# The last tile of each batch mixed on GpSimd, and mixed rows loaded in two halves

**Trace summary.** How to read it: one execution, slowest core, us unless ns; L and a number is a source line. 1 busy time by engine, 2 the same in 40 slices (tenths; PEclk the granted TensorE clock), 3 DMA queues, 4 the chain that set the end, 5 groups by cost and what they waited for, 6 DMA issues and landing times. The chain is left out here.

```text
span 748.3 us, 13170 instructions
## 1 busy us (share of the span) xinstructions
PE 587.9 (79%) x4618; PEld 466.0 (62%) x4618; DVE 406.1 (54%) x1016; ACT 294.2 (39%) x688; POOL 297.5 (40%) x295
## 2 busy tenths in 40 slices
PE   3899859999715278898899889877589986999950
PEld 3788758889614145467556545744468875999950
DVE  5727914554355286665774546640682782444426
ACT  3353315555301014364552545444235331555530
POOL 6363587777426540100010000000146458777740
PEclk9789969999958557999999999998789996999985
DMA  8421123353238824640570364000043102333328
GB/s 245 142 87 49 32 85 106 106 179 106 72 107 273 189 40 120 161 62 25 198 119 2 108 173 64 1 2 2 28 152 90 48 11 71 105 103 103 108 95 306
DMA packets 49710, 76.17 MB, mean 102 GB/s; under 512 B 7312, under 2 KB 29520, under 8 KB 49616
## 3 DMA queue, kind: packets, MB, share of 16 engines
q1 hardware_dynamic: 38448, 47.93, 21.2%
q0 software_dynamic: 10688, 27.28, 14.4%
q10 hardware_dynamic: 512, 0.13, 0.1%
HBM read 46.28 MB, written 29.10 MB: 101 GB/s over the span
## 5 line engine op out<-in xcount | busy, mean ns | idle before, releaser
L1702 DVE TENSOR_REDUCE peak<-psum 128x1 f32<-128x512 f32 x224 | 95.7, 484 | 50.3 <-PE psum L1428 49.2
L1415 PE MATMUL psum<-kx,qx 63*128 63x256 f32 (+2 forms) x256 | 87.6, 425 | 26.2 <-DVE peak L1702 13.3
L1184 POOL DMA_DIRECT2D qx<-extended_qk x16 | 9.5, 594 | 178.6 <-DMA extended_qk<-qklo 155.6
L1428 PE MATMUL psum<-mask_b,ident_b 64*128 64x128 bf16 x1024 | 74.9, 231 | 0.0
L1415 PEld LDWEIGHTS psum<-kx,qx 63*128 63x128 f32 x256 | 42.6, 202 | 45.8 <-DVE peak L1702 22.2
L1328 ACT ACTIVATE probs<-psum 128x896 f32<-128x896 f32 x64 | 58.8, 919 | 29.6 <-PE psum L1428 29.6
L1463 PE MATMUL psum<-qx,kx 64*128 64x512 f32 (+1 forms) x128 | 54.9, 463 | 12.5 <-DMA qx<-neg_peak 4.4
L120 PE MATMUL psum<-a_eguhi,a_xnlo 128*128 x156 | 49.1, 357 | 3.1 <-issue 1.8
L120 PE MATMUL psum<-b_eguhi,b_xnlo 128*128 x156 | 49.1, 357 | 3.0 <-issue 1.5
L1428 PEld LDWEIGHTS psum<-mask_b,ident_b 64*128 64x128 bf16 x1024 | 38.2, 100 | 20.0 <-issue 9.5
L1550 PE MATMUL psum<-probs,vx 128*32 128x128 f32 (+3 forms) x512 | 42.7, 485 | 1.6 <-DVE peak L1702 1.0
(11 more groups left out here) (350 smaller groups left out, 1863.9 us busy)
## 6 DMA issues: line engine op xcount, KB each, us to landing
extended_qk<-qkhi SPq DMA_DIRECT2D x32, 256.0 KB, 4.6
kx<-extended_qk SPq DMA_DIRECT2D x16, 384.0 KB, 4.7
qx<-extended_qk POOLq DMA_DIRECT2D x16, 384.0 KB, 9.2
extended_qk<-qklo SPq DMA_DIRECT2D x16, 256.0 KB, 5.7
probs<-mixed SPq DMA_DIRECT2D x3, 1024.0 KB, 8.3
raw<-in_wg SPq DMA_DIRECT2D x16, 176.0 KB, 2.4
raw<-in_wu SPq DMA_DIRECT2D x16, 176.0 KB, 2.6
raw<-in_wd SPq DMA_DIRECT2D x16, 176.0 KB
```

What stands on the lines that cost most here:

```text
L1184: eng.dma_start(dst.bitcast(F32), extended_qk[b % 2, n, feats].rearrange("(h d) g c -> (d g) h c", d=HD))\
L1415: pe.matmul(psum[:, bank, col:col + keys], qx[q // 2 % 2][u][rows, j, i * P:(i + 1) * P], kx[q // 2 % 2][u][rows, j, 0:keys], start=col == ...
L1428: last[t] = pe.matmul(out, ident_b[half_of(t), h, :], mask_b[half_of(t), h, which, :], start=False, stop=h == 1, skip_group_check=True)
L1702: last = nc.vector.reduce_max(peak[:, at:at + 1], psum[:, ring[m % len(ring)], col:col + (i + 1) * P], AX_X)
```

**Timings so far.**

| what | value |
|---|---|
| median of 3 runs | 757.35 us (754.81 to 757.53) |
| profiled execution: time, span | 750.14 us, 748.3 us |
| VectorE busy | 406.1 us (54%) |
| TensorE busy (matmul) | 587.9 us (79%) |
| GpSimd busy | 297.5 us (40%) |
| VectorE in 735 to 749 us | 9.98 of 14.00 us; TensorE, ScalarE and GpSimd 0.00 |

**Task.**

```python
x = x + 0.5 * ffn(layernorm(x))          # layer a
x = x + attention(layernorm(x))
x = x + 0.5 * ffn(layernorm(x))          # layer b, same weights

def ffn(xf):                             # 2048 tokens, 8 experts, 2 chosen by each token
    scores = sigmoid(xf @ gate_w.T)
    topk_w, topk_idx = top_k(scores, 2)
    topk_w = topk_w / (topk_w.sum(-1) + 1e-20) * 2.5
    shared_out = silu(xf @ shared_wg.T) * (xf @ shared_wu.T) @ shared_wd.T
    picked = all_out[topk_idx, token]    # the outputs of the two chosen experts
    return shared_out + (topk_w[..., None] * picked).sum(axis=1)
```

**Change tried.**

`mix_tokens` is told how many tiles to mix. In layer b VectorE mixes three tiles of each batch. GpSimd mixes the fourth with four instructions: two tensor_scalar that multiply the two landed rows by their weights, in place, and two tensor_tensor that add them to x. In both layers each 1 MB load becomes two of 512 KB (tiles 0 and 1, tiles 2 and 3) with a semaphore each; VectorE waits for the second ahead of tile 2, GpSimd ahead of its tile. Each batch's store waits for both engines.

```diff
-def mix_tokens(dve, nc, tokens, both, weights, mixed_upto, mix_done, tokens_done):
+def mix_tokens(dve, nc, tokens, both, weights, mixed_upto, mix_done, tokens_done, tiles=TT, rest_loaded=None):
 
-    for i in range(TT):
+    for i in range(tiles):
+        if i == TT // 2 and rest_loaded is not None:
+            dve.wait_ge(rest_loaded, 16)
         nc.vector.scalar_tensor_tensor(tokens[:, i, :], both[:, i, 0:D], weights[:, 0, i:i + 1], tokens[:, i, :],
                                        ALU.mult, ALU.add).then_inc(mix_done, 1)
-    for i in range(TT):
+    for i in range(tiles):
         dve.wait_ge(mix_done, mixed_upto + i + 1)
...
                 for c in range(1 if first else NCH):
-                    sp.dma_start(landing_of(c).rearrange("p (a b) -> p a b", b=2 * D),
-                                 mixed[c * 2 * S:(c + 1) * 2 * S, :].rearrange("(i p w) d -> p i (w d)", p=P, w=2))\
-                        .then_inc(mixed_loaded[c], 16)
+                    for half in range(2):
+                        tiles = slice(half * TT // 2, (half + 1) * TT // 2)
+                        sp.dma_start(landing_of(c).rearrange("p (a b) -> p a b", b=2 * D)[:, tiles, :],
+                                     mixed[c * 2 * S:(c + 1) * 2 * S, :]
+                                     .rearrange("(i p w) d -> p i (w d)", p=P, w=2)[:, tiles, :])\
+                            .then_inc((mixed_loaded[c], rest_loaded[c])[half], 16)
                 if not first:
                     for c in range(1, NCH):
                         sp.wait_ge(tokens_done, c)
+                        sp.wait_ge(last_tiles_done, c)
                         sp.dma_start(out_rows[c - 1], x[:, (c - 1) * TT:c * TT, :]).then_inc(stored, 16)
...
                     sp.wait_ge(tokens_done, NCH)
+                    sp.wait_ge(last_tiles_done, NCH)
                     sp.dma_start(out_rows[NCH - 1], x[:, (NCH - 1) * TT:, :]).then_inc(stored, 16)
...
+                if not first:
+                    for c in range(NCH):
+                        i = TT - 1
+                        t = c * TT + i
+                        both = landing_of(c).rearrange("p (a b) -> p a b", b=2 * D)
+                        pool.wait_ge(rest_loaded[c], 16)
+                        pool.wait_ge(sum_done, NCH)
+                        for w in range(2):
+                            nc.gpsimd.tensor_scalar(both[:, i, w * D:(w + 1) * D], both[:, i, w * D:(w + 1) * D],
+                                                    weight[:, w, t:t + 1], None, ALU.mult).then_inc(last_tile_scaled, 1)
+                        pool.wait_ge(last_tile_scaled, 3 * c + 1)
+                        nc.gpsimd.tensor_tensor(x[:, t, :], x[:, t, :], both[:, i, 0:D], ALU.add).then_inc(last_tile_scaled, 1)
+                        pool.wait_ge(last_tile_scaled, 3 * c + 3)
+                        nc.gpsimd.tensor_tensor(x[:, t, :], x[:, t, :], both[:, i, D:2 * D], ALU.add)\
+                            .then_inc(last_tiles_done, 1)
...
                 for c in range(1 if first else NCH):
+                    tiles = TT if first else TT - 1
                     dve.wait_ge(mixed_loaded[c], 16)
                     dve.wait_ge(sum_done, NCH)
                     own = slice(c * TT, (c + 1) * TT)
                     mix_tokens(dve, nc, x[:, own, :], landing_of(c).rearrange("p (a b) -> p a b", b=2 * D),
-                               weight[:, :, own], c * TT, mix_done, tokens_done)
+                               weight[:, :, own], c * tiles, mix_done, tokens_done, tiles, rest_loaded[c])
```

More of the change, by code:

```diff
@@ L314, in ffn @@
         tokens_done = sem("tokens_done")
+        rest_loaded = [sem(f"rest_loaded{c}") for c in range(NCH)]
+        last_tile_scaled = sem("last_tile_scaled")
+        last_tiles_done = sem("last_tiles_done")
         stored = sem("stored")
```

**Outcome.** The kernel now needs 0.73% more time.

The changed kernel took 759.83 us (median of 20 runs, 754.5 to 764.94), and the kernel before took 753.3 us (20 runs, 750.95 to 760.09): ratio of the means 1.0073, 95% interval 1.0052 to 1.0095. That is slower by about 5.5 us in the means (759.46 against 753.92); the medians lie 6.5 us apart. The profiled execution of the changed kernel has a span of 757.7 us.

A forecast was written before the change was run, and what follows sets the result against it. VectorE was taken to bound the tail after the last TensorE work. There 18.8 us against 12.8 gave +6.0 us, the first layer's end about -0.5 us, sum +5.5 us: predicted 762.8 us, range 757 to 766.5.

The forecast's parts named there:

- Two engines that add up: Tail of the last layer: VectorE's 9.6 us and GpSimd's 12 add to 21.6, less overlaps 18.8 against 12.8, +6.0 us.
- the one of 1.27 us: A 128x128 VectorE instruction with two SBUF inputs beside GpSimd's tensor_tensor (61.85 to 63.16) took 1.27 us, its like 0.29.
- The other way that the prediction named: Tail: mixing hardly blocks GpSimd, both engines overlap, and with the earlier start about 756 us; no chance of its own given.
- GpSimd's price: Tail: GpSimd's 16 instructions at 0.7 to 0.75 us each, about 12 us in all.
- its start: Tail: GpSimd starts near 732.2, when the first batch has landed; side by side it would end near 745.0.
- The end of the span: Behind the last store: issued at 745.01, span end at 748.3 before; the sum held no term for this stretch.
- The halved loads: Two tiles begun before the second half lands: 0.8 us less in the tail, about -0.5 us at the first layer's end.

**Why the prediction was right or wrong.**

**The outcome and its main cause.** The change made the kernel slower by 0.73% (0.52 to 0.95%), about 5.5 us. The main cause is that it made GpSimd the engine that finishes last, and the profile shows what that costs in two parts. First, GpSimd's drain, the instruction that ends its queue's part of the program, lasts until 6.4 us behind GpSimd's last instruction, and so the span ends 3.3 us later than the last store alone would have it end. A single late memset on GpSimd, put into the kernel before, gave that by itself: 3.3 us in the profile, ratio 1.0064 (1.0033 to 1.0095). Second, the last store is issued 2.9 us later than with the halved loads alone (20.04 us behind the first load's issue, against 17.1). Of this 1.3 us is GpSimd's start: its tile lies in the half that lands second, so it begins 5.0 us behind the first load's issue, where VectorE, with the halved loads alone, begins after 3.7 us. The other 1.6 us is its stretch of work: 15.0 us for one tile of each batch beside VectorE, where VectorE alone takes 13.4 us for all four tiles. Against both stand the halved loads, which bring the last store 1.5 us nearer by themselves and shorten the end of layer a by some 1.5 us.

**The time: right, by luck.** Slower by 5.5 us was forecast (762.8 us, range 757 to 766.5), and the measured 759.83 us lies in the range. But nearly all of the forecast stood at the last store, which was to come 6.0 us later behind the first load and came 1.4 us later; and the 3.3 us that the drain added behind the store were not in the sum. That these errors offset each other is luck; step by step it went as follows.

**Two engines that add up: the mechanism right, the size wrong.** The prediction took it that VectorE's mixing instructions and GpSimd's block each other, so that 9.6 us of VectorE and 12 us of GpSimd become one line but for 2 us, and put +6.8 us on the end for that before the earlier start. The collision is real: with VectorE's addend in PSUM instead of SBUF, GpSimd's additions took 0.72 us instead of up to 0.83 and VectorE's mixing 0.48 us instead of up to 1.04. But it costs the end 1.6 us only: both engines together took 15.0 us from GpSimd's start, and GpSimd undisturbed 13.4. In the changed kernel's timeline:

```profile
740.92 1.03 POOL L553 TENSOR_SCALAR b_eguhi<-b_eguhi,weight 128x256 f32<-128x256 f32 x1
741.09 0.69 DVE L134 SCALAR_TENSOR_TENSOR x<-b_eguhi,weight,x 128x256 f32<-128x256 f32 x1
...
741.70 0.47 DVE L134 SCALAR_TENSOR_TENSOR x<-b_eguhi,weight,x 128x256 f32<-128x256 f32 x1
741.92 0.83 POOL L556 TENSOR_TENSOR x<-x,b_eguhi 128x256 f32<-128x256 f32 x1
742.10 0.94 DVE L130 SCALAR_TENSOR_TENSOR x<-b_egulo,weight,x 128x256 f32<-128x256 f32 x1
```

Beside GpSimd's tensor_tensor the mixing instruction took 0.94 us and ended 0.29 us behind it, just as the one of 1.27 us did that the prediction had read in layer a. Beside a tensor_scalar, with one wide input, the two shared more of their time: a mixing instruction that lay wholly within one took 0.69 us and ended 0.17 us ahead of it, the next began 0.25 us ahead of its end and took the usual 0.47 us, and the tensor_scalar took 1.03 us where it takes 0.92 undisturbed. The prediction had only seen the first case and carried it over to all 16 instructions; and VectorE had 8 instructions less to do than before, so most of what it lost cost nothing. The Trainium skill says of this, on the page "SBUF — State Buffer", section "Who interferes with whom", that a VectorE instruction with two SBUF inputs contends with a GpSimd instruction that reads SBUF. The trace agrees: up to 1.04 us with two, 0.476 us with one. The same page of the Trainium skill says in its section "Terms" that the two engines share a pair of ports, that one holds it for its whole instruction, and that the loser blocks fully. Beside a tensor_tensor the trace fits that (0.94 us, ended behind it); beside a tensor_scalar it doesn't (0.69 us within one of 1.03 us, ended ahead of it), and there the measurement decides. The other way that the prediction named, both engines overlapping with about 756 us, was nearer on this step, but had nothing of the drain either.

**GpSimd's price too low, and its start too early.** Each of its 16 instructions was put at 0.70 to 0.75 us, the tensor_scalar from one of half the width. Its tensor_tensor took 0.72 us undisturbed, its tensor_scalar 0.92, which makes 3.3 us per batch, where VectorE mixes all four tiles of a batch in 3.17 us. So GpSimd's quarter of the work takes as long as VectorE needs for the whole, even without any collision: 13.4 us from its first instruction, the same as VectorE alone with the halved loads (732.04 to 745.41). And the prediction let both engines begin together. With the collision taken away the last store still came 18.6 us behind the first load, 1.5 us later than with VectorE doing everything, and that 1.5 us is the start: GpSimd had to wait for its tile's half until 5.15 us behind the first load's issue, VectorE with the halved loads until 3.69. A tile of the first half for GpSimd was not tried.

**The end of the span: missed.** The prediction's sum left the end behind the last store's issue at the 3.3 us of before. It was 6.6 us. GpSimd's drain stood in the trace of the kernel before as well, 7.6 us long from 723.6, and was hidden: from its end to the landing of the last store there were another 16.7 us. Whoever moves work to an engine behind its last DMA has to look for it.

**The halved loads: right in direction, sized too small.** 0.8 us at layer b's end and 0.5 us at layer a's were forecast, for two tiles begun ahead of the second half. Alone, the halves gave 1.5 us at the end of layer b, and 1.7 us of hand-over at layer a. What was missed is that the second half lands earlier too: VectorE went on 5.0 us behind the first issue (202.84 to 207.88 at layer a), and the load in one piece took 5.8 us (205.02 to 210.81). About 0.6 us of layer a's gain is lost at once: from attention's first instruction to the mixing of batch 1 it is 17.2 us (216.55 to 233.79) and was 16.6 us (220.27 to 236.87).

**What stays open.** The stretches above sum to +3.8 us: -1.5 and +0.6 around layer a's end, -1.5, +2.9 and +3.3 at layer b's. The timing says 3.9 to 7.2 us. The middle of the kernel, where the programs don't differ, varied by more than that from profile to profile (503.6 us from attention's start to the last scatter in the kernel before, 510.5 in the same program with the memset, 512.0 in the changed one). There TensorE's granted clock was 0.89 of full speed on average in the first of these and 0.87 in the other two, a mix of its two levels (1.2 and 2.4 GHz), and TensorE was busy 414.4, 425.1 and 426.2 us. Over whole runs the granted clock had a median of 0.869 in the changed kernel (20 runs) and 0.876 in the kernel before (23 runs), and the runs of the kernel before are themselves mostly the shorter the higher it is (747.38 us at 0.889, 758.58 us at 0.87). The longer end of the changed kernel, at 0.5, lowers its mean a little by itself. So part of the rest may lie in the clock; why it differs isn't shown, and the rest isn't placed. Whether layer a's gain lasts to the end wasn't settled either, as the halves alone timed at 0.9982 (0.9954 to 1.0009).

**What to carry to other kernels.**

Before work is moved to an idle engine at the very end, price it there by rows of the same operation, and look at what that engine does behind its last instruction: here a drain of 6.4 us that had cost nothing turned into the end of the span. Look also at when its inputs land: here its tile came with the second half. Where two engines might block each other, test the exact pair of operations; one stretched instruction in the trace shows that they can collide, not that their times add. Loading in pieces with a semaphore each brought the last store 1.5 us nearer in the trace, though by the timing alone (0.9982, 0.9954 to 1.0009) no gain is shown; its companion cost more than that.

**What the hardware showed.**

- GpSimd's drain at the end of layer b ended 6.4 us behind its last instruction, whether that was an indirect DMA, a tensor_tensor of 256 columns or a memset of one column; at the end of layer a it was 7.1 us (last scatter done at 203.4, drain from 202.2 for 8.3 us). It isn't of one length everywhere: at the end of attention it ended 11.9 us behind GpSimd's last instruction (447.3, drain from 446.6 for 12.7 us), and at the program's start, ahead of any DMA of GpSimd's, it took 0.18 us. What it waits for no run shows.
- On GpSimd a tensor_scalar of 128x256 with a column of weights took 0.92 us, longer than a tensor_tensor of the same size, 0.72 us.
- 1 MB in two DMAs of 512 KB let VectorE begin 3.6 to 3.7 us behind the first issue and go on at 4.9 to 5.1 us; 1 MB in one let it begin at 5.8 us.
